# Sums of convolution taps made by adding transfers instead of by VectorE

**Profiler page.** One profiled execution on the slowest core, in us unless ns is written; L12 is line 12 of the kernel. 1 busy time (PEld: TensorE's weight loads), 2 busy tenths in 40 slices (PEclk: granted clock), 3 DMA queues, 4 the chain that ended last, 5 costly groups with the idle time before them and its releaser, 6 DMA issues.

```text
span 1927.3 us, 27271 instructions
## 1 busy us (share of the span) xinstructions
PE 1858.5 (96%) x8996; PEld 911.0 (47%) x8996; DVE 1567.2 (81%) x2073; ACT 1043.5 (54%) x1425; POOL 294.9 (15%) x283
## 2 busy tenths in 40 slices
PE   4889999999999999989999999999999999999997
PEld 2334444444444444534454545455454545545453
DVE  7799988787878689858888888888888888888884
ACT  6647864475448413555555555555555555555552
POOL 4100000000000000012222131222212131221212
PEclk9999999999999999989999999999999999999999
DMA  6333336443634473374363544535353443536341
GB/s 241 102 120 142 126 121 224 137 134 135 223 122 141 139 204 106 102 189 85 70 127 66 107 89 87 109 76 120 65 117 79 99 97 78 118 68 124 70 88 22
DMA packets 264634, 224.85 MB, mean 117 GB/s; under 512 B 142213, under 2 KB 224922, under 8 KB 264314
## 3 DMA queue, kind: packets, MB, share of 16 engines
q1 hardware_dynamic: 249258, 194.26, 40.7%
q10 hardware_dynamic: 14848, 29.36, 4.2%
q0 software_dynamic: 464, 0.40, 0.2%
HBM read 157.39 MB, written 66.59 MB: 116 GB/s over the span
## 4 chain that ended last, share of the span: by engine, by line
PE 55%; DVE 0%; ACT 0%; POOL 0%; POOLq 0%; issue 0%; DVEq 0%; ACTq 0%
PE pg L1884 38%; PE px L1935 9%; PE pu L1912 4%; PE pu L1902 2%; PE pu L1925 2%; POOL al L1553 0%; DVE mg L1776 0%; POOLq L1389 0%; ACT L1636 0%; ACT ah L1641 0%; DVE mg L1773 0%; ACT lin_right L1623 0%; ACT sf L1620 0%; ACT sf L1619 0%; DVE nn L1717 0%
## 5 line engine op out<-in xcount | busy, mean ns | idle before, releaser
L574 PE MATMUL kpair<-chs,wring 128*128 128x512 f16 x1984 | 603.2, 381 | 11.9 <-DVE work_room L615 6.9
L574 PE MATMUL kpair<-cls,wring 128*128 128x512 f16 x992 | 377.1, 380 | 0.0
L574 PEld LDWEIGHTS kpair<-chs,wring 128*128 128x128 f16 x1984 | 192.8, 97 | 248.9 <-issue 15.1
L1553 POOL TENSOR_TENSOR al<-ex,ah 128x512 f16<-128x512 f32 x128 | 163.7, 1279 | 699.3 <-ACT ah L1641 699.3
L1884 PE MATMUL pg<-nh,y_room 128*128 128x512 f16 x768 | 259.8, 379 | 0.1
L1884 PE MATMUL pg<-ch,y_room 128*128 128x512 f16 x768 | 259.8, 379 | 0.0
L488 ACT ACTIVATE chs<-work_room 128x1048 f16<-128x1048 f32 (+1 forms) x104 | 112.1, 1078 | 253.5 <-PE kpair L574 206.4
L1788 DVE SCALAR_TENSOR_TENSOR ex<-ex,mask_t 128x512 f32<-128x512 f32 x128 | 138.0, 1078 | 49.4 <-ACT ex L1636 45.2
L1641 ACT ACTIVATE ah<-ex 128x512 f16<-128x512 f32 x128 | 80.6, 630 | 174.7 <-DVE ex L1788 171.0
L574 PEld LDWEIGHTS kpair<-cls,wring 128*128 128x128 f16 x992 | 96.7, 98 | 114.9 <-issue 2.6
L1884 PE MATMUL pg<-cl,y_room 128*128 128x512 f16 x384 | 145.5, 379 | 0.0
(11 more groups left out here) (290 smaller groups left out, 3231.4 us busy)
## 6 DMA issues: line engine op xcount, KB each, us to landing
wring<-tap_scratch SPq DMA_DIRECT2D x57, 512.0 KB, 3.5
wring<-tap_scratch SPq DMA_DIRECT2D x24, 768.0 KB, 4.3
conv_scratch<-y_room ACTq DMA_DIRECT2D x8, 2048.0 KB, 11.7
spare<-h_scratch SPq DMA_DIRECT2D x32, 512.0 KB, 4.9
spare<-in_adj SPq DMA_DIRECT2D x64, 256.0 KB, 6.4
out_t<-in_x SPq DMA_DIRECT2D x128, 128.0 KB, 3.0
xc_t<-conv_scratch SPq DMA_DIRECT2D x32, 512.0 KB, 8.5
adj_t<-in_adj SPq DMA_DIRECT2D x64, 256.0 KB, 7.0
```

What stands on the lines that cost most here:

```text
L574: last = nc.tensor.matmul(kp[(2 * leaf + ob) % KRING][:, :, :], w[:, t, k, ob * P:(ob + 1) * P], x[:, :, k, t * QB:(t + E) * QB], start=(i ...
L1553: nc.gpsimd.tensor_tensor(al[m % 2][:, :], ex[m % 2][:, :], ah[m % 2][:, :], ALU.subtract)\
```

**Starting point.**

| | before |
|---|---|
| median of three runs | 1931.08 us (1929.5 to 1931.26) |
| the profiled execution | 1929.1 us, its span 1927.3 us |
| TensorE busy | 1858.5 us, 96% of the span |
| VectorE busy | 1567.2 us, 81% |
| ScalarE busy | 1043.5 us, 54% |
| GpSimd busy | 294.9 us, 15% |
| the first tap product on TensorE | begins at 72.74 us |

**Computes.**

```python
h = relu(layernorm(x))                       # x: (32, 512, 256)
xc = transpose(h, (0, 2, 1))
c = relu(bn1(conv1d(xc, conv1_w, 0)))        # one tap, 256 -> 256
c = bn2(conv1d(c, conv2_w, 8))               # 17 taps, 256 -> 256
x_conv = transpose(relu(c + xc), (0, 2, 1))
s = h @ w_se.T + b_se                        # distances of nodes, A = exp(-dist) * adj
x_nmp = A @ relu(h @ w_msg.T + b_msg)
out = x + gated_unit(concat(x_conv, x_nmp), h)   # w_ih, w_hh: reset, update, new
```

**Change tried.** Sums that VectorE made with `tensor_tensor` are made by transfers that GpSimd issues. An adding transfer (`accum_op`) adds what it reads to what stands at its destination. In the set-up `gbc` is loaded from the input and three more slices of the input are added to it, one behind the other, after GpSimd's fourth, fifth and sixth batch; `pair` is loaded and one slice is added after the eighth batch. From leaf 3 on a tap sum is a copy of the first taps and an addition of the second, and `gbc` is loaded and added to at leaves 9 and 18. The first tap sum stays on VectorE.

```diff
--- before.py
+++ after.py
@@ -273,6 +273,9 @@
         prod_ready, vector_took, scalar_took, mixed, low_mixed, fin_ready = map(sem, (
             "prod_ready", "vector_took", "scalar_took", "mixed", "low_mixed", "fin_ready"))
         tap_summed, tap_high, tap_rest = map(sem, ("tap_summed", "tap_high", "tap_rest"))
+        gbc_loaded, gbc_copied, gbc_added, pair_copied, pair_added, sum_copied, sum_added = map(sem, (
+            "gbc_loaded", "gbc_copied", "gbc_added", "pair_copied", "pair_added", "sum_copied", "sum_added"))
+        FIRST_ADDS = 3
         tap_out = [sem(f"tap_out{i}") for i in range(WRING)]
         tap_in = [sem(f"tap_in{i}") for i in range(WRING)]
         stored = shared["stored"]
@@ -674,17 +677,47 @@
             firsts, seconds = table[:, off:n:2 * by, :], table[:, off + by:n:2 * by, :]
             return firsts, seconds
 
-        def dve_tap_sum(dve, p):
+        def dve_first_tap_sum(dve):
+
+            firsts, seconds = tap_views(0)
+            dve.wait_ge(gbc_added, 16 * FIRST_ADDS)
+            nc.vector.tensor_tensor(tap_sum[:, :, :], firsts, seconds, ALU.add).then_inc(tap_summed, 1)
+
+        def pool_first_gbc_add(pool, i):
+
+            if i == 0:
+                pool.wait_ge(gbc_loaded, 16)
+            else:
+                pool.wait_ge(gbc_added, 16 * i)
+            pool.dma_start(gbc[:, :, :], io["conv2_w"][:, (1, 8, 9)[i]:16 if i else 8:2, :], accum_op=ALU.add).then_inc(gbc_added, 16)
+
+        def pool_pair_add(pool):
+
+            pool.wait_ge(pair_copied, 16)
+            pool.dma_start(pair[:, :, :], io["conv2_w"][:, 8:16, :], accum_op=ALU.add,
+                           max_dma_last_dim=4 * KD * D).then_inc(pair_added, 16)
+
+        def pool_gbc_sum(pool, p):
+
+            first_tap = 0 if p == 9 else 8
+            pool.wait_ge(tap_rest, p - 6)
+            pool.dma_start(gbc[:, :, :], io["conv2_w"][:, first_tap:first_tap + 8:2, :]).then_inc(gbc_copied, 16)
+            pool.wait_ge(gbc_copied, 16 * (p // 9))
+            pool.dma_start(gbc[:, :, :], io["conv2_w"][:, first_tap + 1:first_tap + 8:2, :], accum_op=ALU.add)\
+                .then_inc(gbc_added, 16)
+
+        def pool_tap_sum(pool, p):
 
             firsts, seconds = tap_views(p)
-            if p in (9, 18):
-                dve.wait_ge(tap_rest, p - 6)
-                t = even if p == 9 else odd
-                nc.vector.tensor_tensor(gbc[:, :, :], t[:, 0::2, :], t[:, 1::2, :], ALU.add).then_inc(gbc_ready, 1)
-            if p // 3 in (0, 3, 6):
-                dve.wait_ge(gbc_ready, p // 9 + 1)
-            wait(dve, tap_rest, p - 2)
-            nc.vector.tensor_tensor(tap_sum[:, :, :], firsts, seconds, ALU.add).then_inc(tap_summed, 1)
+            s = p // 3
+            pool.wait_ge(tap_rest, p - 2)
+            if s in (1, 2):
+                pool.wait_ge(pair_added, 16)
+            if s in (3, 6):
+                pool.wait_ge(gbc_added, 16 * (FIRST_ADDS + p // 9))
+            pool.dma_start(tap_sum[:, :, :], firsts).then_inc(sum_copied, 16)
+            pool.wait_ge(sum_copied, 16 * s)
+            pool.dma_start(tap_sum[:, :, :], seconds, accum_op=ALU.add).then_inc(sum_added, 16)
 
         def tap_sources(p):
 
@@ -695,8 +728,13 @@
         def act_tap_high(act, p):
 
             act.wait_ge(s["w2_scaled"], 1)
-            act.wait_ge(gbc_ready, 1 + (p >= 9) + (p >= 18))
-            act.wait_ge(tap_summed, p // 3 + 1)
+            act.wait_ge(gbc_added, 16 * (FIRST_ADDS + p // 9))
+            if p < 3:
+                act.wait_ge(tap_summed, 1)
+            else:
+                act.wait_ge(sum_added, 16 * (p // 3))
+            if 3 <= p < 9:
+                act.wait_ge(pair_added, 16)
             wait(act, prod_ready, 2 * (p - WRING + 1))
             if p >= WRING:
                 act.wait_ge(tap_out[p % WRING], 16 * (p // WRING))
@@ -730,7 +768,7 @@
             sp.wait_ge(tap_out[p % WRING], 16 * (NLEAF // WRING))
             sp.dma_start(ring_row(leaf % WRING)[:, 0:n], taps_dram[p, :, 0:n]).then_inc(tap_in[leaf % WRING], 16)
 
-        gbc_ready, scales_ready, conv1_ready = sem("gbc_ready"), sem("scales_ready"), sem("conv1_ready")
+        scales_ready, conv1_ready = sem("scales_ready"), sem("conv1_ready")
 
 
 
@@ -757,7 +795,7 @@
         cb_all = sq_junk
         s = {n: sem(n) for n in ("pool_step bn_ready bn_inverse cbound_ready cb_out cb_in ones_ready vec_in mb_in raw1_in raw2_in0 raw2_in1 raw2_in2 id_in dve_step "
                                  "act_step veps_ready root_ready w1_scaled norm_ready diag_ready row_ready "
-                                 "turned w1_high w1_rest pairs_ready squared w2_summed w2_rooted wdiag_ready norm_spread w2_scaled").split()}
+                                 "turned w1_high w1_rest squared w2_summed w2_rooted wdiag_ready norm_spread w2_scaled").split()}
 
 
         gw = shared["gates"]
@@ -824,9 +862,11 @@
             for j in range(3, 6):
                 sp_load(sp, j)
             tap_table_load(1)
+            sp.dma_start(gbc[:, :, :], io["conv2_w"][:, 0:8:2, :]).then_inc(gbc_loaded, 16)
             sp_load(sp, 6)
             tap_table_load(2)
             sp_load(sp, 7)
+            sp.dma_start(pair[:, :, :], io["conv2_w"][:, 0:8, :]).then_inc(pair_copied, 16)
             for j in range(G):
                 sp_first_h_store(sp, j)
             bounds = shared["bounds"]
@@ -946,11 +986,18 @@
                 pool_rows(pool, j)
                 if j == 0:
                     first_layer_bound()
+                if 3 <= j < 3 + FIRST_ADDS:
+                    pool_first_gbc_add(pool, j - 3)
+            pool_pair_add(pool)
             output_bound()
             for c in range(2):
                 pool.dma_start(gw["msg_bias"][:, c, :], io["b_msg"].partition_broadcast(P)).then_inc(s["mb_in"], 16)
             for leaf in range(NALL):
                 g, p = divmod(leaf, NLEAF)
+                if g == 0 and p % 3 == 0 and p + 3 < NLEAF:
+                    if p + 3 in (9, 18):
+                        pool_gbc_sum(pool, p + 3)
+                    pool_tap_sum(pool, p + 3)
                 if g == 0 and p in (8, 16):
                     pool.wait_ge(tap_rest, p + 1 if p == 8 else 18)
                     pool_pads(pool, 1, slice(1, 2) if p == 8 else slice(0, 1))
@@ -1142,19 +1189,13 @@
                     tap_sum_of_squares()
                 if i == G:
                     tap_scale()
-                    dve_tap_sum(dve, 0)
+                    dve_first_tap_sum(dve)
                 if i >= 2:
                     dve_first_split(dve, i - 2)
                 if i == 2:
                     first_layer_scales()
-                if i == 4:
-                    for k in range(2):
-                        dve.wait_ge(s[f"raw2_in{k}"], 16)
-                    v.tensor_tensor(pair[:, :, :], even[:, :, :], odd[:, :, :], ALU.add).then_inc(s["pairs_ready"], 1)
                 if i == 6:
                     tap_norm_diagonal()
-                    dve.wait_ge(s["pairs_ready"], 1)
-                    v.tensor_tensor(gbc[:, :, :], pair[:, 0::2, :], pair[:, 1::2, :], ALU.add).then_inc(gbc_ready, 1)
             for p in range(2):
                 dve_tap_rest(dve, p)
             for leaf in range(3):
@@ -1277,8 +1318,6 @@
                     if p == 3:
                         convolution_scales()
                     if p + 2 < NLEAF:
-                        if (p + 3) % 3 == 0 and p + 3 < NLEAF:
-                            dve_tap_sum(dve, p + 3)
                         if p:
                             dve_tap_rest(dve, p + 2)
                 for j in h_outs(g, p):
```

**Predicted.** TensorE was taken as busy except in the set-up and at one first-group wait for VectorE. Set-up 2.5 us longer, 4.5 us back in the first group: -2 us, giving 1929.0 us, range 1921 to 1938.

**Effect.** Run time went up by 0.69%.

| | before | after |
|---|---|---|
| median | 1929.5 us (5 runs) | 1943.21 us (5 runs, 1939.63 to 1945.2) |
| ratio to before | | 1.0069, 95% interval 1.0058 to 1.008 |
| span of the profiled execution | 1927.3 us | 1940.5 us |
| VectorE busy | 1567.2 us | 1547.8 us |
| first tap product begins | 72.74 us | 82.95 us |

The kernel became slower by about 13 us, though VectorE lost 19 us of work. Of these 13 us, 10.2 are there when the first tap product begins, and the rest when TensorE resumes behind VectorE's accumulation of leaf 6 (134.01 us before, 147.80 us after). From 260 us on, nearly all of TensorE's instructions come 13.2 to 13.4 us later than before, up to the end.

A forecast was written before the change was run, and what follows sets the result against it.

The forecast's parts named there:

- Where the change acts: the set-up, and one wait of TensorE's in the first group: Only the set-up before the first tap product and one TensorE wait for VectorE (4.22 us) matter; elsewhere TensorE is busy.
- The additions take 7 to 9 us each and put the set-up 2.5 us back: Set-up: GpSimd stands at three dependent 1 MB additions, 7 to 9 us each, making the set-up about 2.5 us longer.
- The copies and additions among the products have 30 us for three products, which should suffice: After the set-up: later copy-and-add pairs have some 30 us per three products, which should be enough.
- 4.5 us come back in the first group: First batch group: two sums leave VectorE ahead of TensorE's wait, returning about 3.5 us, perhaps 1 us from other waits.
- The other side: Set-up: additions take 11 us or more, first tap sum near 65 us, end near 1936 us; chance of slower 0.27.

**Why the prediction was wrong.**

The kernel took 1943.21 us where 1929.0 us, 2 us less than before, had been forecast. The main cause of the loss is the pair table made by transfers: with it alone back on VectorE the kernel took 1933.42 us, so its 2 MB load and its 2 MB addition account for 9.8 us of about 13; the 3.3 us that are left come with the three chained additions onto the first table, at which GpSimd stands. The two make each other worse: with the pair table's transfers kept and two of the three additions left out, the kernel took 1936.89 us, 6.3 us less.

*Where the change acts: the set-up, and one wait of TensorE's in the first group.* The set-up was right as the place: with its sums (the pair table and the first table) back on VectorE the kernel took as long as before (ratio 1.0005, 0.9996 to 1.0015).

*The additions take 7 to 9 us each and put the set-up 2.5 us back.* The chain was seen, and without the pair table's transfers it went nearly as forecast: with that table back on VectorE the additions took 8.4 to 10.2 us, GpSimd's sixth and seventh batch came at 40.44 and 49.09 us (40.83 and 50 us forecast) and the first tap sum at 58.79 us (57.5 us). The first product was 4.2 us late, not 2.5 us, and 5 us if one counts that this execution had started 1 us earlier than that of the kernel before. In the change as it is, the first addition took 13.5 us beside the pair table's load, and the other two 9.1 and 9.5 us. GpSimd's sixth batch came at 44.85 us, the seventh at 54.14 us, the first tap sum at 64.74 us, and the first product 10.2 us late. The term that failed is thus mainly the 2 MB load, which was named as running beside the first addition and given no price of its own. The reading of the destination, for which an addition was reckoned dearer than a plain transfer, shows no cost: plain loads of 1 MB onto the same table took 10.2 and 10.7 us later in the same kernel.

*SyncE's queue was left out.* That load was put ahead of the stores of the normalized batches. ScalarE, which must not overwrite a batch before its store has landed, stood 6.61 us for the first store. Moving the load behind the sixth store took this wait down to 0.92 us, but gave nothing back (1942.44 us): the load then ran beside the third addition, which took 15.2 us, and the first tap sum came at 64.20 us all the same. "DMA: Bandwidth & Descriptors" of the Trainium skill, section "Queues, rings and completion order", says that on each DMA engine descriptors are consumed in ring order; the trace agrees, with the store issued 2.3 us behind the load (24.20 against 21.94 us) and landed 1.9 us behind it (13.7 us after its issue, against 14.0 us), just before ScalarE went on at 37.99 us.

*The copies and additions among the products have 30 us for three products, which should suffice.* This step failed at the first of them. The tap sum of leaf 3 (the first that transfers make) needs the pair table, whose 2 MB addition is issued at 63.10 us, behind GpSimd's last batch, and takes 15.9 us; a copy of 5.5 us and another addition of 11.3 us follow, and ScalarE splits the sum at 96.79 us instead of 83.56 us. Of these 13.2 us, 10.2 were there with the first product; ScalarE's wait of 2.80 us for the sum makes up nearly all the rest. They are the whole loss: in the kernel before, the kernel after and six variants of it, TensorE's resumption behind the accumulation of leaf 6 came 50.5 to 51.8 us after this split, however early or late the first product was. ScalarE works in program order, so while it stands for one sum, the halves and splits behind it stand too, and with them VectorE. An early set-up alone therefore does not help: with two of the three additions left out and the load moved, the first product came at 68.75 us, 4 us ahead of before, ScalarE stood 9.79 us for leaf 3's sum, and the kernel still took 1937.8 us; with leaf 3's sum on VectorE in addition it took 1927.57 us.

*4.5 us come back in the first group.* VectorE was relieved as forecast, but nothing clear of the noise came back: with only the first group's part of the change in place the kernel was as long as before (1930.44 us). There VectorE waited 2.44 and 3.80 us for batch loads for which it had not waited before, as their landing time rose from 5.0 to 8.0 us (median) beside the new transfers. TensorE's wait of 4.22 us, which was to go, fell to 3.06 us only in the kernel after.

*The other side.* The way to slower was named as additions of 11 us or more, with the first tap sum near 65 us and an end near 1936 us. The tap sum did come at 64.74 us, but the kernel ended 7 us behind that price. A tap sum 9.8 us late gives about 1936 us only if the 4.5 us of the first group come back, which they did not, and leaf 3's chain was not in it.

**What to carry to other kernels.**

A sum that VectorE makes in 4.4 us cost 10 us here as transfers, although VectorE was 81% busy: ask when the whole chain lands (load, addition, copy, addition), when its first reader needs it, and whether that reader works in order. A load put ahead of small stores in the same queue delays whoever waits for the stores, and moving it helped nothing here, as it met another chained transfer. An early start of the busiest engine is worth nothing if a later link of the chain stays late: compare the moments of several links in all runs, take as the binding one that from which the distance to the end is constant, and confirm it with a run that moves that link alone.

**What the runs showed of the hardware.**

An addition of 1 MB from device memory onto a table in SBUF (the on-chip memory that the engines read) took 8.4 to 10.5 us in the kernel after and its variants with no 2 MB load beside it, and 13.5 to 15.2 us beside one; additions of 2 MB took 15.9 to 17.9 us. Plain loads of 1 MB onto the same table, issued by GpSimd too, took 9.4 to 11.5 us, so here the adding itself cost nothing that shows. "DMA: Bandwidth & Descriptors" of the Trainium skill, section "Anatomy of one DMA — SWDGE (gpsimd) path", fits a transfer issued by GpSimd as 2.0 us and its bytes at 436 GB/s, which for 1 MB is an estimate of 4.4 us; the additions and the plain loads took 1.9 to 2.6 times that here, and the measurement decides.

Among the products an addition of 512 KB from SBUF onto SBUF took 5.5 us and a plain copy of that size 5.3 us (medians of eight each), so there too the addition itself cost hardly more than the move. The medians hide the one that counted: leaf 3's addition took 11.3 us. GpSimd was held 1.2 to 1.6 us to issue an addition or a 1 MB load, and 0.7 us for a plain copy of 512 KB.
